# Reordered projection groups, second-batch values in the head, split early loads, and ten residual additions on VectorE in a fused attention and recurrent-layer kernel

## The edit

Three stages are rearranged; the arithmetic stays.

- Head: the value groups of the second batch join the head, between those of the first; all 8 tiles' transposes go ahead of them. The load of the biases and of bo_bc is issued before the value stores, and VectorE does its four small constant operations ahead of the head's evictions. The memset of vst on GpSimd follows the head's eight rstd computations. Eight vhead buffers take the place of four.
- Slots: slots 0 to 15 have one projection group each, K and Q alone. From then on V, K and Q of the next batch are taken by tile and half, each slot's first group is never a Z, and scores wait for Q by halves of a batch. The norm of the next x tiles and its transposes are spread over more slots (half of stats1 in each of slots 0 and 1 of four, the product in slot 2, the transposes in slot 3, their copy in the next slot). zT is evicted in odd slots. The early tiles' work is split as well: ez and exr are loaded by separate issues with separate semaphores, exl has a region of its own, and ez is loaded as soon as the previous tile's x1 is there. SyncE's order of issues follows.
- Output part: the additions of tiles 3, 7, 11, 15, 19, 23, 27, 28, 29 and 31 go to VectorE (`h_res`), the others stay on GpSimd; hbuf has 8 buffers instead of 6. Tile 31 is done in two halves (tanh, product, addition, store), and tiles 30 and 31 have an rstd of their own.

The core of the diff; what is left out are buffers, semaphores and the halves of the functions named `_a` and `_b`:

```diff
@@ -20,9 +20,23 @@
 
 
 def head_groups():
-    return ([("V", 0, i % 4, i // 4) for i in range(8)]
+    return ([("V", i // 4 % 2, i % 4, i // 8) for i in range(16)]
             + [("K", 0, i // 2, i % 2) for i in range(8)]
             + [("Q", 0, i // 2, i % 2) for i in range(8)])
+
+
+def fill(n, i):
+
+    if n == NB - 1:
+        return ("F", 0, i // 3, i % 3)
+    if n == NB - 2:
+        if i < 8:
+            return ("V", n + 1, i // 2, i % 2)
+        return ("K" if i < 16 else "Q", n + 1, i % 4, i // 4 % 2)
+    tt, j = i // 6, i % 6
+    if j < 2:
+        return ("V", n + 1, tt, j)
+    return ("KQ"[tt % 2], n + 1, j - 2, tt // 2)
 
 
 def slot_groups(G):
@@ -31,27 +45,14 @@
         return {128: [("Z", 7, 2, 0), ("Z", 7, 2, 1)],
                 130: [("Z", 7, 3, 0), ("Z", 7, 3, 1)]}.get(G, [])
     n, s = G // 16, G % 16
-    out = []
     zt, zh = s // 4, s % 4
-    if zh < 2:
-        if zt < 2:
-            if n > 0:
-                out.append(("Z", n - 1, 2 + zt, zh))
-        else:
-            out.append(("Z", n, zt - 2, zh))
-    if n < NB - 1:
-        first = (s // 4) * 6 + (0, 1, 2, 4)[zh]
-        for i in range(first, first + (1 if zh < 2 else 2)):
-            if i < 8:
-                out.append(("V", n + 1, i // 2, i % 2))
-            elif i < 16:
-                out.append(("K", n + 1, (i - 8) // 2, i % 2))
-            else:
-                out.append(("Q", n + 1, (i - 16) // 2, i % 2))
+    if n == 0:
+        out = [("KQ"[zt % 2], 1, zh, zt // 2)]
     else:
-        first = (s // 4) * 6 + (0, 1, 2, 4)[zh]
-        for i in range(first, first + (1 if zh < 2 else 2)):
-            out.append(("F", 0, i // 3, i % 3))
+        first = zt * 6 + (0, 1, 2, 4)[zh]
+        out = [fill(n, i) for i in range(first, first + (1 if zh < 2 else 2))]
+    if zh < 2 and (zt >= 2 or n > 0):
+        out.append(("Z", n - 1, 2 + zt, zh) if zt < 2 else ("Z", n, zt - 2, zh))
     if n == 6 and s in MV_SLOTS:
         out.append(("M", 0, MV_SLOTS[s], 0))
     return out
@@ -80,6 +81,13 @@
+H_DVE = (3, 7, 11, 15, 19, 23, 27, 28, 29, 31)
+H_DONE = [sum((t in H_DVE) == (w in H_DVE) for t in range(w + 1)) for w in range(32)]
+H_RING = 8
 
...
@@ -160,7 +170,7 @@
     bo_bc = at("bo_bc", [128, D], F32, oBO)
     ez = at("ez", [128, D], F32, oXR)
     exr = at("exr", [128, D], F32, oXR + 4096)
-    exl = at("exl", [128, D], BF16, oXR)
+    exl = at("exl", [128, D], BF16, oEXL)
...
         def scores(G):
             n = G // 16
-            if G % 16 == 0:
-                t.wait_ge(e_act, ACT_CNT[BN[("Q", n, 3, 1)]])
-                t.wait_ge(e_dve, DVE_CNT[BN[("Q", n, 3, 1)]])
+            if G % 8 == 0:
+                t.wait_ge(e_act, ACT_CNT[BN[("Q", n, 3, G % 16 // 8)]])
+                t.wait_ge(e_dve, DVE_CNT[BN[("Q", n, 3, G % 16 // 8)]])
...
             mm.then_inc(p_t2, 1)
 
-        for u in range(4):
-            flip1(u)
+        flip1(0)
         for i, key in enumerate(head_groups()):
+            if i < 7:
+                flip1(i + 1)
             group(key)
-            if i in (12, 14, 17, 19):
-                flip1(4 + (12, 14, 17, 19).index(i))
         def w_part(n, k):
...
@@ -654,25 +691,20 @@
                             AL.mult).then_inc(s_cb, 1)
 
         stats1(0)
-        for u in range(4):
-            if u < 3:
+        for u in range(8):
+            if u < 7:
                 stats1(u + 1)
             apply1(u)
             if u >= 1:
                 flip1_out(u - 1)
-        flip1_out(3)
-        for i, key in enumerate(head_groups()):
-            evict(key)
-            if i in (9, 11, 13, 15):
-                stats1(4 + (i - 9) // 2)
-                apply1(4 + (i - 9) // 2)
-            if i in (12, 14, 17, 19):
-                flip1_out(4 + (12, 14, 17, 19).index(i))
+        flip1_out(7)
         v.wait_ge(d_b, 16 * 5)
         v.tensor_scalar(hb[0][:], bvec[0][:], 0.5, None, AL.mult)
         v.tensor_scalar(hb[1][:], bvec[1][:], 0.5, None, AL.mult)
         v.tensor_copy(c0b[:], bvec[3][:])
         v.tensor_scalar(c02[:], bvec[3][:], 2.0, None, AL.mult).then_inc(s_cst, 1)
+        for key in head_groups():
+            evict(key)
         for G in range(NG + 3):
             n, s = G // 16, G % 16
             gs = slot_groups(G)
@@ -684,24 +716,30 @@
                 rowmax(G)
             if 2 <= G <= NG + 1:
                 ptrans(G - 2)
+            if G % 4 == 0 and 4 <= G <= 96:
+                flip1_out(G // 4 + 7)
             for key in gs[1:]:
                 evict(key)
-            if G < NG and n < 6:
-                u = (n + 2) * 4 + s // 4
+            if n < 6:
+                u = G // 4 + 8
                 if s % 4 == 0:
-                    stats1(u)
+                    stats1a(u)
                 elif s % 4 == 1:
+                    stats1b(u)
+                elif s % 4 == 2:
                     apply1(u)
-                elif s % 4 == 3:
-                    flip1_out(u)
-            if 32 <= G < 96:
+            if 32 <= G <= 96:
                 e = (G - 32) // 8
-                if G % 8 == 3:
-                    post_stats(e)
+                if G % 8 == 0 and e > 0:
+                    post_apply(e - 1)
+                elif G % 8 == 1:
+                    post_stats_a(e)
+                elif G % 8 == 3:
+                    post_stats_b(e)
                 elif G % 8 == 6:
-                    post_stats2(e)
+                    post_stats2_a(e)
                 elif G % 8 == 7:
-                    post_apply(e)
+                    post_stats2_b(e)
             if n == 6 and s in (3, 6, 9, 12):
                 flip2_out(s // 3 - 1)
...
+        def h_res(w):
+            v.wait_ge(d_h1[w % 12], 16 * (w // 12 + 1))
+            if w < 31:
+                v.wait_ge(h_ap, w + 1)
+                v.tensor_tensor(h1[w % 12][:], h1[w % 12][:], hbuf[w % H_RING][:],
+                                AL.add).then_inc(h_pd, 1)
+                return
+            for half in range(2):
+                c = slice(half * 512, half * 512 + 512)
+                v.wait_ge(h_ap, 32 + half)
+                v.tensor_tensor(h1[w % 12][:, c], h1[w % 12][:, c], hbuf[w % H_RING][:, c],
+                                AL.add).then_inc(h_pd, 1)
...
                     hq = hq_cu(w, half)
@@ -759,10 +812,20 @@
                     v.tensor_tensor(cu[w][:, c], hbank[hq % 6][:], bo_bc[:, c],
                                     AL.add).then_inc(h_ev, 1)
                 v.wait_ge(h_ev, 4 * w + 2)
-            h_add(w)
+            h_add(w, 0)
+            h_add(w, 1)
+            if w >= 4 and w - 4 in H_DVE:
+                h_res(w - 4)
             if w >= 1:
                 h_stats(w - 1)
+        h_res(27)
+        h_add(31, 0)
+        h_stats(30)
+        h_add(31, 1)
         h_stats(31)
+        h_res(28)
+        h_res(29)
+        h_res(31)
...
@@ -840,7 +903,9 @@
                 evict(key)
             if 32 <= G < 96 and G % 8 == 4:
                 post_norm((G - 32) // 8)
-            if G >= 4 and G % 2 == 0:
+            if 5 <= G < 112 and G % 2 == 1:
+                oevict((G - 5) // 2)
+            elif G >= 112 and G % 2 == 0:
                 oevict((G - 4) // 2)
 
...
@@ -884,9 +967,6 @@
                     in_=wo_d.rearrange("(f p) m -> p f m", p=128)).then_inc(d_w["Z"], 16)
         g.memset(mhalf[:], -0.5).then_inc(s_mh, 1)
         g.wait_ge(s_mh, 1)
-        for i in range(3):
-            mem = g.memset(vst[i][:], 0.0)
-        mem.then_inc(s_ms, 1)
 
...
                 normp(G - 1)
-            if G < NG and n < 6 and s % 4 == 1:
+            if n < 6 and s % 4 == 2:
                 rstd1((n + 2) * 4 + s // 4)
-            if 32 <= G < 96:
+            if 32 <= G <= 96:
                 e = (G - 32) // 8
                 if G % 8 == 4:
                     post_r1(e)
                 elif G % 8 == 5:
                     g.wait_ge(p_n1, e + 1)
+                    g.wait_ge(d_exr, 16 * (e + 1))
                     g.tensor_tensor(exr[:], exr[:], ez[:], AL.add).then_inc(p_x1, 1)
-                elif G % 8 == 7:
-                    post_r2(e)
+                elif G % 8 == 0 and e > 0:
...
         def h_out(w):
-            g.wait_ge(h_ap, w + 1)
+            g.wait_ge(h_ap, w + 1 if w < 31 else 33)
             g.wait_ge(d_h1[w % 12], 16 * (w // 12 + 1))
-            g.tensor_tensor(h1[w % 12][:], h1[w % 12][:], hbuf[w % 6][:], AL.add).then_inc(h_po, 1)
-
-        for w in range(36):
-            if w % 2 == 0 and 2 <= w <= 32:
-                h_rstd(w // 2 - 1)
-            if w >= 4:
+            g.tensor_tensor(h1[w % 12][:], h1[w % 12][:], hbuf[w % H_RING][:],
+                            AL.add).then_inc(h_pp, 1)
+
+        for w in range(31):
+            if w % 2 == 0 and w >= 2:
+                h_rstd(w // 2 - 1, w - 2, 2)
+            if w >= 4 and w - 4 not in H_DVE:
                 h_out(w - 4)
+        h_rstd(15, 30, 1)
+        h_rstd(16, 31, 1)
+        h_out(30)
 
...
```

(131 more changed lines are left out.)

86 lines of the change are left out of this document (45 added, 41 removed).

## The computation

```python
# x is (8, 4096, 1024), float32; H = 16 heads, hd = 64
q, k, v = (heads(ln(x) @ W.T) for W in (Wq, Wk, Wv))    # (N, H, S, hd)
# the einsum's q and k run over the 16 heads, its h over the positions:
# each position attends between its own 16 heads
att = softmax(einsum('nqhd,nkhd->nhqk', q, k) / sqrt(hd))
out = einsum('nhqk,nkhd->nqhd', att, v).reshape(N, S, D)
x1 = x + ln(out @ Wo.T + bo)
# recurrent layer over the first axis (8 steps), on ln(x1)
def step(c, xt):
    ft = sigmoid(xt @ wf.T + c @ uf.T + bf)
    it = sigmoid(xt @ wi.T + c @ ui.T + bi)
    gt = tanh(xt @ wc.T + c @ uc.T + bc)
    return ft * c + it * gt
h = tanh(ln(x1) @ wo.T + c_final @ uo.T + bo2)
result = x1 + ln(h)
```

## Where the time went without the edit

| what | value |
|---|---|
| time, median of 3 (lowest to highest) | 1448.91 us (1448.73 to 1460.34) |
| profiled execution: time, span of its slowest core | 1440.71 us, 1439.2 us |
| spans of the 8 cores | 1426.5 to 1439.2 us |
| busy: TensorE, VectorE, ScalarE, GpSimd | 1318.3, 823.0, 562.3, 423.3 us |
| 84 to 110 us: TensorE busy, granted clock | 16.29 us, 0.74 |
| 110 to 320 us: TensorE busy, granted clock | 191.42 us, 0.96 |
| 320 to 610 us: TensorE busy, granted clock | 252.00 us, 0.96 |
| 610 to 700 us: TensorE busy, granted clock | 87.24 us, 1.00 |
| 1416.8 to 1439.2 us: TensorE, GpSimd busy | 0.22, 17.04 us |

### One profiled run, no edit

One profiled execution on the slowest core, in us unless ns is written; L12 is line 12 of the kernel. 1 busy time (PEld: TensorE's weight loads), 2 busy tenths in 40 slices (PEclk: granted clock), 3 DMA queues, 4 the chain that ended last, 5 costly groups with the idle time before them and its releaser, 6 DMA issues.

```text
span 1439.2 us, 25930 instructions; the slowest of 8 cores (1426.5 to 1439.2 us)
## 1 busy us (share of the span) xinstructions
PE 1318.3 (92%) x8256; PEld 739.5 (51%) x8256; DVE 823.0 (57%) x1447; ACT 562.3 (39%) x1570; POOL 423.3 (29%) x887
## 2 busy tenths in 40 slices
PE   3878998978798898999999999999999999999993
PEld 1646675755556475765444444444444444444441
DVE  3446785877768686567454554545445453226774
ACT  1226664555555555456322222222222222213664
POOL 4014443554444454233110010101101010002887
PEclk9989999999999999999999999999999999999997
DMA  9975777666676674872742222222222112019784
GB/s 195 167 121 124 140 137 159 154 120 178 147 183 138 157 177 126 289 268 82 259 137 88 88 88 74 88 84 93 103 86 91 45 59 73 1 29 336 265 291 190
DMA packets 126372, 202.52 MB, mean 141 GB/s; under 512 B 72704, under 2 KB 78848, under 8 KB 123136
## 3 DMA queue, kind: packets, MB, share of 16 engines
q1 hardware_dynamic: 110256, 175.71, 39.3%
q0 software_dynamic: 15984, 25.17, 13.1%
HBM read 158.91 MB, written 83.89 MB: 169 GB/s over the span
## 4 chain that ended last, share of the span: by engine, by line
PE 68%; DMA 15%; DVE 6%; issue 3%; POOL 3%; SPq 3%; ACT 1%; POOLq 0%; DVEq 0%; ACTq 0%
PE ps_s L413 10%; PE ps_s L425 10%; PE ps_big L425 10%; PE ps_big L413 10%; PE ps_big L300 6%; DMA exr<-xr 6%; PE ps_big L326 4%; PE ps_big L288 3%; PE ps_big L309 3%; PE ps_s L484 3%; PE ps_o L484 2%; DMA wv<-wvT 2%; DMA xl_scr<-exl 2%; PE ps_big L484 2%; SPq L1010 2%
## 5 line engine op out<-in xcount | busy, mean ns | idle before, releaser
L906 POOL TENSOR_SCALAR pn<-p,rl 128x128 bf16<-128x128 f32 x512 | 181.8, 371 | 353.2 <-DVE rl L573 352.7
L808 ACT ACTIVATE p<-ps_s,nm 128x128 f32<-128x128 f32 x512 | 181.5, 368 | 230.1 <-DVE nm L577 225.7
L288 PE MATMUL ps_big<-wv,xT 128*128 128x512 bf16 x512 | 133.2, 409 | 26.7 <-DVE zb L559 13.6
L300 PE MATMUL ps_big<-xT,wq 128*128 128x256 bf16 x1024 | 127.2, 280 | 17.2 <-DVE zb L559 14.2
L300 PE MATMUL ps_big<-xT,wk 128*128 128x256 bf16 x1024 | 123.4, 275 | 1.5 <-DMA wk<-wkT 0.7
L645 DVE SCALAR_TENSOR_TENSOR ti<-ti,tg 128x512 f32<-128x512 f32 x64 | 44.2, 690 | 140.6 <-ACT tg L857 140.6
L326 PE MATMUL ps_big<-wo,zT 128*128 128x512 bf16 x512 | 121.8, 382 | 0.8 <-ACT zT L819 0.8
L300 PEld LDWEIGHTS ps_big<-xT,wq 128*128 128x128 bf16 x1024 | 99.9, 100 | 31.6 <-issue 18.7
L300 PEld LDWEIGHTS ps_big<-xT,wk 128*128 128x128 bf16 x1024 | 98.7, 99 | 13.3 <-issue 1.9
L808 ACT ACTIVATION_READ_ACCUMULATOR p<-ps_s,nm 128x1 f32 x512 | 104.9, 205 | 0.0
L577 DVE TENSOR_REDUCE nm<-ps_s 128x4 f32<-128x512 f32 x128 | 87.8, 686 | 28.7 <-PE ps_s L345 27.4
(11 more groups left out here) (154 smaller groups left out, 2429.2 us busy)
## 6 DMA issues: line engine op xcount, KB each, us to landing
z_scr<-zb SPq DMA_DIRECT2D x32, 512.0 KB, 7.3
h<-x_scr SPq DMA_DIRECT2D x32, 512.0 KB, 6.6
out<-h SPq DMA_DIRECT2D x32, 512.0 KB, 3.5
xin<-x SPq DMA_DIRECT2D x28, 512.0 KB, 6.8
zb<-z_scr SPq DMA_DIRECT2D x24, 512.0 KB, 4.3
xrb<-xr SPq DMA_DIRECT2D x24, 512.0 KB, 3.5
x_scr<-xrb SPq DMA_DIRECT2D x24, 512.0 KB, 2.9
vst<-v_scr SPq DMA_DIRECT2D x64, 128.0 KB, 8.2
```

The costliest lines, as they stand in the source:

```text
L288: mm = t.matmul(bank[:], xT[n % 2][:, ft * 512 + i * 128:ft * 512 + (i + 1) * 128], wv[:, ft * D + half * 512:ft * D + half * 512 + 512], ...
L300: mm = t.matmul(bank[:, e * 256:(e + 1) * 256], w[:, ft * D + c * 128:ft * D + (c + 1) * 128], xT[n % 2][:, ft * 512 + half * 256:ft * 512 ...
L808: ex = a.activation(p32[G % 2][:, c], psS[G % 2][:, c], AF.Exp, bias=nm[G % 2][:, pk:pk + 1], accum_out=ls[G % 2][:, pk:pk + 1])
L906: op = g.tensor_scalar(pn[G % 2][:, c], p32[G % 2][:, c], rl[G % 2][:, pk:pk + 1], 1.0, AL.mult, AL.mult)
```

## Expected

The prediction took TensorE to bound the kernel, with gains in its holes outside 700 to 1416 us: 18 + 28 + 12 = 58 us, so 1448.9 becomes about 1391 us, 8 times in 10 between 1370 and 1415.

## Timing with the edit

The edit saved 5.4% of the run time.

The change makes the kernel faster: the ratio of the times is 0.9456, with a 95% interval from 0.9407 to 0.9505, and its executions took 1371.27 to 1375.43 us, without those in which one die ran at a lower granted clock (up to 1617.72 us), which are left out of every ratio here. The profiled one has a span of 1370.4 us, against 1439.2. The kernel before took 1440.71 us when profiled and 1448.7 us or more in its other executions, so the two traces explain 68.8 of some 77 us.

What follows compares the result with a forecast made beforehand.

Steps and rivals of the forecast that it cites:

- The term for the slots: Slots, 110 to 610 us: split, separately awaited early loads and wider spacing remove most waits for exr, zb and xln; 28 us.
- Its mechanism: Slots: one buffer region lets exr load only after the previous tile's store; VectorE stands 50.8 us, TensorE waits behind it.
- The term for the start: Head: second batch's value groups fill waits, the bias load comes earlier, first rstd no longer behind the memset; 18 us.
- a risk: Head: vst loads and the next xin load, later in SyncE's queue, may hold back some of the 18 us.
- The term for the end: Output part: ten additions on VectorE, eight buffers, last tile in halves; 12 us, 3 off TensorE's waits, 9 off the tail.
- The other side: Head to end: value tiles delay vst and xin loads, VectorE blocks and paces the end; about 1465 us, slower 0.03.

## Looking back

### Why the direction was right and the terms were not

The forecast was 1391 us, the changed kernel took 1372; it is faster, as foreseen, and near the lower edge of the range of 1370 to 1415. Of its three terms the start was far too large, the slots far too small, and the end half again too large. That the time fell into the range owes something to luck: the slots gave 32 us more than forecast, and the start and the end together 19 us less.

**The main cause.** The gain comes from slots 32 to 96, in which two batches' tiles are also normed. There VectorE stood 50.8 us, in eight waits, for the residual input exr to land; since it works in order, row maxima and evictions stood behind it, and TensorE with them. This stage went from 319.7 to 259.5 us in the mean of the cores. Two separate edits shorten this wait. The earlier, split loads of ez and exr, put alone into the old kernel, gave a ratio of 0.974 (0.9684 to 0.9795) and 35 us of this stage; the wait for exr was gone with them. Moving VectorE's norm of the next x tiles and the load that follows it, alone, gave 0.9684 (0.9609 to 0.9758) and 35 us; its larger part is the load alone, since with nothing but the next x tile's load issued behind ez and exr instead of ahead of them the ratio was 0.9799 (0.9684 to 0.9913) and the stage 23 us shorter. Both together gave 0.9507 (0.9400 to 0.9613), 56 us of the stage. So the wait for exr is not all of it: when it was gone, TensorE still waited 19.6 us for xln and for ScalarE (mean of the cores; 44.8 us of waits before), and with the second edit added 3.2. The order of the projection groups alone gave 1.0001 (0.9965 to 1.0037).

**The term for the slots: 28 us, measured some 60.** The prediction added TensorE's waits for the zb evictions and for xln, 37.8 us, and took three quarters of them. That step had the right place and the wrong size, for two reasons that the traces show. The stage's whole idle time was 49.2 us on the slowest core (324.05 less 274.81 busy), and all but 1.0 of it went; besides the waits counted there were 11 us of waits for ScalarE. The forecast's own figures for 110 to 610 us, 443.4 of 500 us busy, already left 56.6 us idle. And busy time at a lower clock was not in the sum at all: some of the stops were followed by slower matmuls. In the kernel before, eight matmuls of 512 columns after one of them take 3.23 us, against 1.89 for eight in full flow:

```profile
411.76 1.24 PE L326 MATMUL ps_big<-wo,zT 128*128 128x512 bf16 x5
412.83 0.39 PE L345 MATMUL ps_s<-kst,qst 72*128 72x128 bf16 x4
415.31 3.23 PE L288 MATMUL ps_big<-wv,xT 128*128 128x512 bf16 x8 [2.08 <-DVE zb L559]
```

The same was so behind the five longest stops of this stage, 3.63 to 6.07 us, but not behind one of 2.26 us for vtok or one of 1.79 us for zb. Without the stops the granted clock of the stage is 1.00 instead of 0.96, and the same work took 258.45 us instead of 274.81, another 16.4 us. The Trainium skill, "TensorE: Matmul & The Clock Gate", Part 1 on the clock gate, says that TensorE's clock stands at half rate unless recent activity has released it; the trace agrees, with 3.23 against 1.89 us.

**Its mechanism was half right.** The prediction laid the late exr on the buffer region shared by exl and ez. What the region does alone was not run. Where the load of exr stood in SyncE's queue was another part: the load of the next x tile, which waits for a product on VectorE, was issued ahead of it, SyncE stood 139.5 us of the stage at it (3.0 with the load moved), and ez followed 10.9 us after the slot's scores; with the x load behind, it followed after 4.8 us, and exr landed in 7.7 us instead of 10.9 (medians). The Trainium skill, "DMA: Bandwidth & Descriptors", in its rules for kernel authors, says that DMAs issued from SyncE, ScalarE and GpSimd all run on the same 16 DMA engines and interleave; the shorter landing fits that, but how much of the 3.2 us is this sharing was not separated. The spreading of VectorE's own work and the later transposes, which the prediction did name, account for the other 12 of the 35 us, and were not run by themselves; TensorE's waits for xln are 13.1 us with the load alone moved and 0.6 with the whole edit.

**The term for the start: 18 us, measured about 3.** The prediction let the second batch's eight value groups fill the waits of the head. The groups did move, but the waits moved too. The first scores come at 91.7 us instead of 83.7, as the x tiles of the second batch are needed in a row early in the head (TensorE waits 4.24 us there for VectorE's copy of one). And the load of the next x tile after the head goes out behind the vst loads, at 92.39 us, so VectorE's wait for the biases turned into a wait of 5.91 us for x. This was named as a risk and then booked at nothing. In the mean of the cores slot 32 starts 3.4 us earlier. With the head's part alone the kernel takes 0.9993 (0.9959 to 1.0027) of its time.

**The term for the end: 12 us, measured 8 to 11.** The output part takes 141.9 instead of 150.0 us in the traces, and its changes alone give 0.9927 (0.9879 to 0.9976). GpSimd's four additions in a row, 9.24 us, became one of 2.34. The prediction split the term as 3 us off TensorE's waits and 9 off what follows its last matmul. What follows fell from 22.2 to 17.4 us, so by 4.8. TensorE's matmuls here took 124.5 us instead of 127.8, but not by fewer waits, since TensorE stood idle for only 0.1 us before: its granted clock was 0.98 and 0.94 in the last 87 us of them, and is 1.00 now. It was 1.00 with the output part's changes alone too; why was not tested.

**Not in the sum: a loss afterwards.** Slots 96 to 127 take 146.2 instead of 137.2 us on the slowest cores, 3.0 us more in the mean. TensorE waits there for the recurrent layer's weights, and the granted clock is 0.93 in slots 96 to 112, against 0.98 before:

```profile
PE ps_big L328 <- DMA ustf<-fw_scr: 5.0, 1, 5.0
PE ps_big L321 <- DMA wc<-fw_scr: 4.4, 1, 4.4
```

That the faster slots meet loads that have not landed is read from this trace; no run tested it.

**The other side** that the prediction named, vst and x loads held up by the eight value tiles and VectorE pacing the end, at 1465 us, came true only in its first part, as the 5.91 us above.

### What to carry to other kernels

An engine that works in order and waits for a transfer may be helped in the queue that issues the transfer (here it was worth 23 us to move one issue): look for what stands ahead of it there and waits for something itself. Count what a stage can give from its idle time and its granted clock, not from the waits of one or two lines, since one cause shows up under several names; when one consumer was freed by reordering alone, the same loss came back as another wait. Work moved into a hole in a stage that is fed by transfers gains only if the transfers it needs are there as well.

### What the runs showed that was not expected

- Two edits of different kind, each worth 35 us of the same stage, give 56 together, and the early part taken out of the changed kernel costs only 18.0 us of it (277.5 against 259.5). What a part is worth depends on what is already there.
- A quarter of the stage's gain is busy time and not idle time: TensorE did the same work in 16.4 us less, at a granted clock of 1.00 instead of 0.96.
- Reordering the groups took TensorE's waits for zb down to 0.2 us, and 43.9 us of waits for the transposed attention weights pt took their place, in an unchanged total time.
